# Edge steps of a four-layer graph network regrouped: pairs of edge tile and node block in place of chunks

### What does this kernel compute?

```python
# layer 1: attention over the edges, grouped by destination
xl = (x @ W_l.T + b_l).reshape(N, H, C); xr = (x @ W_r.T + b_r).reshape(N, H, C)
m = leaky_relu(xl[src] + xr[dst] + (edge_attr @ W_e.T).reshape(-1, H, C), 0.2)
logits = einsum('ehc,hc->eh', m, att[0])
ex = exp(logits - segment_max(logits, dst)[dst])
agg = segment_sum(ex / (segment_sum(ex, dst)[dst] + 1e-16) * xl[src], dst)
# layer 2: message network, mean over the destination
m = relu(concatenate([x[src], x[dst]], 1) @ W1 + b1) @ W2 + b2
s = segment_sum(m, dst) / maximum(segment_sum(1, dst), 1)
```

### What does the change do?

The unit becomes a pair of one 128-edge tile and one node block: 512 + 16 = 528 pairs, four of them to a step, 132 steps in all. The four tiles of a step can have four blocks, so TensorE loads four offsets for each step (20 for a loop turn of four steps, as the turn looks one step ahead) where one packed word was decoded. All of a step's work is now addressed by the step: 3 indirect gathers for each step (396 in a loop), rows spilled to memory for each step with the near rows among them. SyncE loads the edge attributes, tile by tile (four DMAs for each step, one before), and the gather indices, which GpSimd copied before. The near one-hots come in two halves of 1024 columns and two steps ahead; the layer 1 sum has four buffers for its operands instead of two. The tables at the start are built for 544 pairs.

```diff
-NQ = NCH + NB
+NPAIR = E // P + NB
+NQ = NPAIR // G
...
-                packed = eng.value_load(bpack[0:1, row, bass.ds(q, 1)], min_val=0, max_val=NB ** PACK - 1)
-                for r in range(a, GS + n):
-                    known[r] = eng.snap(packed // NB ** (r + 1) % NB)
...
+            def bring_places(q, n):
+
+                _, places = nc.values_load_multi_w_load_instructions(
+                    slotB[0:1, bass.ds(q * G, n * G)], engines=(mybir.EngineType.PE,), min_val=0,
+                    max_val=(NB - 1) * P, skip_runtime_bounds_check_because="clipped to the last block in the table")
+                return places
...
+            def places_of(q, s):
+
+                if s == 0:
+                    turn = bring_places(q, GS + 1)
+                    for k in range(GS + 1):
+                        known[k] = turn[k * G:(k + 1) * G]
+                return known[s], known[s + 1]
...
 # gather (GpSimd)
-                                pool.tensor_copy(idx[1 - u][:, :],
-                                                 srcI[:, bass.ds(((2 * t + u) + 1) * IXQ * G, IXQ * G)]) \
-                                    .then_inc(S(f"{layer}_idx"), 1)
...
-                            for j in range(tiles):
+                            for j in range(FAR):
                                 pool.indirect_dma_start(dst(r, j), None, table[:, :],
...
-                with pool.Fori(1, NCH // (2 * IXQ)) as t:
+                with pool.Fori(1, NQ // (NIX * GS)) as t:
...
 # SyncE, for each step of the layer 1 loop
+                for j in range(G):
+                    load(atr[s % GS][:, j * ED:(j + 1) * ED],
+                         attrs_dram[:, bass.ds(tiles[j], 1), :].rearrange("p t k -> p (t k)"), f"l1_attr{s % GS}")
...
+                load(spill_dram[:, bass.ds(q, 1), :].rearrange("p o c -> p (o c)"), g64[s], f"l1_spill{s}")
+                bring_attrs(q + GS - 1, s + GS - 1)
...
 # the layer 1 sum (TensorE)
-                    last = pe.matmul(acc[0:SUMW, bass.ds(b * P, P)], pay[s % SLOTS][:, j, 0:SUMW], oh[s % SLOTS][:, j, :],
+                    last = pe.matmul(acc[0:SUMW, bass.ds(places[j], P)], pay1b[s][:, j, 0:SUMW], oh1b[s][:, j, :],
                                      start=False, stop=True, skip_group_check=True)
...
 # the layer 1 loop (VectorE)
-                onehot_S("l1", q + 1, (s + 1) % GS, i + (s + 1) // GS)
...
-                v.tensor_tensor(prod[:, 0:FAR * C], ga[s % SLOTS][:, 0:FAR * C],
-                                ring[:, bass.ds(c % GS * (G * HID), FAR * C)], ALU.add)
+                v.tensor_tensor(prod[:, :], ga[s % SLOTS][:, 0:G * C], g64[s], ALU.add).then_inc(S("l1_z"), 1)
+                onehot_S("l1", q + 2, (s + 2) % GS, i + (s + 2) // GS, 0)
                 onehot_T("l1", q + 1, (s + 1) % GS, i + (s + 1) // GS, ("l1_ga",), idb[(s + 1) % GS][:, P:P + EC])
...
+                onehot_S("l1", q + 2, (s + 2) % GS, i + (s + 2) // GS, 1)
```

More of the change, by code:

```diff
@@ L22 @@
 NCH = E // EC
-NQ = NCH + NB
+NPAIR = E // P + NB
+NQ = NPAIR // G
 NT = NQ + 4
+NPT = NT * G
 KVOL = 125
@@ L31 @@
 NG = P // H1
-KG = NQ * G // NG
+KG = NPAIR // NG
 TL = KG * P
 EXT = KG // 3
-IXQ = 4
+NKB = -(-KG // 4)
+NIX = 3
 NW = 28
@@ L43 @@
 IDW = P + EC
-PACK = GS + 3
 SUMW = C + H1 + 1
@@ L122, in build @@
         ends = sb("ends", [P, 4])
[L124 to L135, removed]
+        slotB = sb("slotB", [1, NPT], I32)
+        tileB = sb("tileB", [1, NPT], I32)
+        srcI = sb("srcI", [P, NPT], I32)
+        dstK = sb("dstK", [P, NPT])
+        dstL = sb("dstL", [P, NPT])
+        pen = sb("pen", [P, NPT])
+        idx = [sb(f"idx{u}", [P, GS * G], I32) for u in range(NIX)]
         low = sb("low", [P, 9792])
@@ L203, in build @@
         run = carve(adj, at, [TL])
+        spare = [o.rearrange("p b e -> p (b e)").bitcast(F32) for o in ohS]
+        oh1b = oh + [spare[0][:, k * G * P:(k + 1) * G * P].rearrange("p (j n) -> p j n", j=G) for k in range(2)]
+        pay1b = pay + [spare[1][:, k * G * HID:(k + 1) * G * HID].rearrange("p (j c) -> p j c", j=G) for k in range(2)]
         gat = [ring[:, s * G * HID:(s + 1) * G * HID].rearrange("p (j c) -> p j c", j=G) for s in range(GS)]
@@ L237, in build @@
         negw = carve(adj, at, [QA], BF16)
-        col_i = carve(adj, at, [NT], I32)
-        cqb, bqb, selF, begun = (carve(adj, at, [NT]) for _ in range(4))
-        bmin = carve(adj, at, [2, NT + 1], I32)
+        qtB = carve(adj, at, [GA])
+        blkB = carve(adj, at, [GA], I32)
+        begunB = carve(adj, at, [GA, NPT], BF16)
+        selB = carve(adj, at, [GA, NPT])
+        cqb, bqb, dstC, srcF = (carve(adj, at, [NPT]) for _ in range(4))
         idrow = [carve(adj, at, [IDW], BF16) for _ in range(2)]
-        more_p = carve(adj, at, [NT * G])
+        more_p = carve(adj, at, [NPT])
         wkv = carve(adj, at, [2 * C])
@@ L359, in _ @@
             wait_next("steps_made")
[L361 to L375, removed]
@@ L378, in keep, with indices, batches, turn @@
[L378 to L383, removed]
+            def indices(layer, u, batch):
+                load(idx[u][:, :], srcI[:, bass.ds(batch * GS * G, GS * G)], f"{layer}_idx{u}")
+            def batches(body, after):
+                def turn(t, following):
+                    for u in range(NIX):
+                        for s in range(GS):
+                            body((NIX * t + u) * GS + s, s, NIX * t + u)
+                        following(t, u)
+                turn(0, after[0])
+                with sp.Fori(1, NQ // (NIX * GS) - 1) as t:
+                    turn(t, after[0])
+                turn(NQ // (NIX * GS) - 1, after[1])
@@ new lines, in landed, with bring_attrs @@
+            def landed(layer, s, i):
+                sp.wait_ge(S(f"{layer}_rows{s}"), i * (16 * FAR) + 16 * FAR)
+                sp.nop(nofuse=True)
+            attrs_dram = io["edge_attr_16"].rearrange("(t p) k -> p t k", p=P)
+            def bring_attrs(q, s):
+                _, tiles = nc.values_load_multi_w_load_instructions(
+                    tileB[0:1, bass.ds(q * G, G)], engines=(mybir.EngineType.SP,), min_val=0,
+                    max_val=E // P - 1, skip_runtime_bounds_check_because="a count of tiles begun, less one")
+                done(sp, "l1_tr", q - GS)
+                sp.nop(nofuse=True)
+                for j in range(G):
+                    load(atr[s % GS][:, j * ED:(j + 1) * ED],
+                         attrs_dram[:, bass.ds(tiles[j], 1), :].rearrange("p t k -> p (t k)"), f"l1_attr{s % GS}")
@@ new lines, in keep @@
+            def keep(q, s, i):
+                landed("l1", s, i)
+                done(sp, "l1_near", q)
+                sp.nop(nofuse=True)
+                load(spill_dram[:, bass.ds(q, 1), :].rearrange("p o c -> p (o c)"), g64[s], f"l1_spill{s}")
+                bring_attrs(q + GS - 1, s + GS - 1)
+            for u in range(NIX):
+                indices("l1", u, u)
+            sp.wait_ge(S("adj_spill"), 16 * NAB)
+            for q in range(GS - 1):
+                bring_attrs(q, q)
@@ L384, in _ @@
+            batches(keep, (lambda t, u: indices("l1", u, NIX * (t + 1) + u), lambda t, u: indices("l2", u, u)))
             for s in range(GS):
-                sp.wait_ge(S(f"l1_spill{s}"), 16 * NCH // GS)
-                sp.wait_ge(S(f"l1_near_out{s}"), 16 * NQ // GS + (16 if s == GS - 1 else 0))
+                sp.wait_ge(S(f"l1_spill{s}"), 16 * NQ // GS)
+            for s in range(1, GS - 1):
+                sp.wait_ge(S(f"l1_attr{s}"), 16 * G * NQ // GS + 16 * G)
             wait_next("l1_logits")
@@ L404, in _ @@
                 load(adj[:, k * NB * AB:(k + 1) * NB * AB], adj_dram[k], "adj_in")
-            chunks("l2", lambda c, s, i: arrived("l2", s, i))
+            batches(lambda q, s, i: landed("l2", s, i),
+                    (lambda t, u: indices("l2", u, NIX * (t + 1) + u), lambda t, u: None))
             done(sp, "l2_near_ps", NQ)
@@ L451, in gather @@
             def gather(layer, table, dst, used):
-                tiles = FAR
                 def turn(t):
[L457 to L467, removed]
-                                pool.tensor_copy(idx[1 - u][:, :],
-                                                 srcI[:, bass.ds(((2 * t + u) + 1) * IXQ * G, IXQ * G)]) \
-                                    .then_inc(S(f"{layer}_idx"), 1)
[L471 to L476, removed]
+                    for u in range(NIX):
+                        pool.wait_ge(S(f"{layer}_idx{u}"), 16 * t + 16)
+                        for r in range(GS):
+                            q = (NIX * t + u) * GS + r
+                            done(pool, used, q - GS)
+                            if layer == "l1" and not (isinstance(t, int) and t == 0 and u == 0):
+                                pool.wait_ge(S(f"l1_spill{r}"), (NIX * t + u) * 16)
                             pool.nop(nofuse=True)
-                            for j in range(tiles):
+                            for j in range(FAR):
```

(96 more changed lines are left out.)

214 lines of the change are left out of this document (75 added, 139 removed).

### What did one profiled run look like?

How to read it: one execution, slowest core, us unless ns; L and a number is a source line. 1 busy time by engine, 2 the same in 40 slices (tenths; PEclk the granted TensorE clock), 3 DMA queues, 4 the chain that set the end, 5 groups by cost and what they waited for, 6 DMA issues and landing times.

```text
span 2022.7 us, 64940 instructions
## 1 busy us (share of the span) xinstructions
PE 1551.9 (77%) x22236; PEld 1208.7 (60%) x22237; DVE 1340.0 (66%) x2301; ACT 395.0 (20%) x1188; POOL 880.2 (44%) x851
## 2 busy tenths in 40 slices
PE   3566669768778788878707777279999999999866
PEld 1344433346566666666606666268888888888723
DVE  8666665376777777778896777746666666666612
ACT  0255520000000011111203111012222222222200
POOL 1000000068888888888400000157777777666200
PEclk8555579888898898999959999689999999999878
DMA  1000034144444454555303333183333333333300
GB/s 31 6 0 0 0 128 165 50 99 95 98 100 100 99 106 103 103 103 106 70 0 85 99 101 83 36 315 90 89 88 85 88 85 83 84 82 81 125 21 11
DMA packets 243945, 166.43 MB, mean 82 GB/s; under 512 B 154036, under 2 KB 229321, under 8 KB 241868
## 3 DMA queue, kind: packets, MB, share of 16 engines
q10 hardware_dynamic: 161856, 62.57, 13.7%
q1 hardware_dynamic: 57483, 65.68, 9.7%
q0 software_dynamic: 24576, 37.80, 9.0%
HBM read 128.55 MB, written 36.99 MB: 82 GB/s over the span
## 4 chain that ended last, share of the span: by engine, by line
PE 39%; DVE 7%; issue 2%; DMA 2%; ACT 2%; POOL 1%; ACTq 0%; DVEq 0%; SPq 0%; POOLq 0%
PE ps L552 11%; PE ps L562 7%; PE ps L779 7%; PE ps L540 5%; PE ps L812 3%; PE ps L843 3%; DVE adj L1398 1%; DVE adj L1402 1%; PE ps L808 1%; PE ps L519 1%; ACT low L994 1%; POOL adj L479 1%; DMA low<-step_ids 1%; DMA adj<-xl_table,idx 1%; ACT low L1016 0%
## 5 line engine op out<-in xcount | busy, mean ns | idle before, releaser
L552 PE MATMUL ps<-low,adj 128*128 128x64 bf16 x13920 | 486.2, 197 | 89.9 <-DVE adj L1296 83.0
L552 PEld LDWEIGHTS ps<-low,adj 128*128 128x128 bf16 x13920 | 451.0, 101 | 135.4 <-DVE adj L1296 107.6
L479 POOL DMA_INDIRECT adj<-xl_table,idx x384 | 438.4, 1142 | 113.1 <-issue 89.0
L479 POOL DMA_INDIRECT adj<-a_table,idx x384 | 398.9, 1039 | 166.5 <-issue 94.8
L1296 DVE TENSOR_TENSOR adj<-low,adj 128x2048 bf16<-128x2048 f16 x291 | 355.3, 1221 | 1.9
L486 POOL COPY idx<-srcI 128x16 int32<-128x16 int32 x2 | 2.4, 1218 | 723.7 <-DMA xl_table<-adj 406.6
L1302 DVE TENSOR_TENSOR low<-col_f,dstL 128x512 f32<-128x512 f32 x288 | 197.5, 686 | 51.7 <-PE ps L779 45.7
L1498 DVE TENSOR_TENSOR low<-ps,adj 128x384 f32<-128x384 f32 x144 | 80.2, 557 | 200.3 <-PE ps L812 150.6
L779 PE MATMUL ps<-low 128*73 128x128 f32 x1152 | 145.8, 279 | 42.4 <-ACT low L994 42.0
L655 PE MATMUL ps<-low 128*128 128x128 bf16 x768 | 109.0, 295 | 81.0 <-issue 59.4
L562 PE MATMUL ps<-low 128*128 128x128 f32 x1152 | 163.6, 285 | 0.0
(11 more groups left out here) (319 smaller groups left out, 1815.3 us busy)
## 6 DMA issues: line engine op xcount, KB each, us to landing
low<-step_ids ACTq DMA_DIRECT2D x294, 160.0 KB
adjacency<-adj SPq DMA_DIRECT2D x8, 2048.0 KB, 7.5
adj<-adjacency SPq DMA_DIRECT2D x8, 2048.0 KB, 11.0
adj<-xl_rows SPq DMA_DIRECT2D x144, 96.0 KB, 2.0
xl_rows<-adj SPq DMA_DIRECT2D x128, 96.0 KB
adj<-xl_table,idx POOLq DMA_INDIRECT x384
adj<-a_table,idx POOLq DMA_INDIRECT x384
adj<-in_edge_attr_dram ACTq DMA_DIRECT2D x147, 32.0 KB
```

The lines of the kernel that those rows point to most:

```text
L479: pool.indirect_dma_start(dst(r, j), None, table[:, :], bass.IndirectOffsetOnAxis(idx[u][:, r * G + j:r * G + j + 1], 0)) \
L552: last = pe.matmul(kv[s % SLOTS][:, 0:C], ohS[s % SLOTS][:, b, :], table[:, part, b * C:(b + 1) * C], start=b == 0 and part == 0, stop=b = ...
```

### How fast was the old version?

| | before |
|---|---|
| median of 3 runs | 2021.82 us (2018.31 to 2023.88) |
| profiled execution, its own time | 2024.54 us |
| its span | 2022.7 us |
| mean granted clock | 0.872 |
| PE busy | 1551.9 us (77%) |
| VectorE busy | 1340.0 us (66%) |
| GpSimd busy | 880.2 us (44%) |
| ScalarE busy | 395.0 us (20%) |

### What did the forecast say?

Layer 1 was taken as bound by GpSimd's gathers, layer 2 by TensorE. Layer 1 12, layer 1 sum 7, layer 2 13 and scans 5, less 8 for tables, gave 29 us gained: 1993 us, range 1950 to 2030.

### What happened to the run time?

New time over old: 1.0031, so close to no change.

The change makes the kernel slightly slower. Over 20 runs of each kernel the median is 2029.43 us after and 2023.01 us before. The ratio is 1.0031, with a 95% interval of 1.0016 to 1.0045. The profiled execution after has a span of 2023.6 us, 0.9 us more than the one before, at a mean clock of 0.849 (0.872 before).

What follows compares the result with a forecast made beforehand.

Steps and rivals of the forecast that it cites:

- the sum for layer 2: Layer 2 loop, TensorE the limit: 571 us before, 33 x (15.3 + 1.6) is 558 after, 13 us gained.
- The loads at a turn's edge: Layer 2 loop on TensorE: 20 register loads, by proportion from the edge-count loop, cost about 1.7 us a turn.
- The strongest way to the slower side: Register loads cost 2.7 us a turn: layer 1 sum 224 us, layer 2 594 us, layer 1 unchanged, kernel about 2080 us.
- The same loads in the layer 1 sum: Layer 1 sum: 4.06 + 1.7 = 5.8 us a turn, some loads hidden, 190 us to 183, 7 us gained.
- Layer 1: Layer 1 loop, bound by GpSimd's gathers: 572 us from first to last gather falls to 560, 12 us gained.
- The copies: Layer 1 loop: with GpSimd's index copies gone, 396 gathers x 1.44 us take 571 us, against 572 before.
- the term of the sum that was too small: Layer 1 loop: near one-hots in halves may disturb gathers less, taking the loop from 571 us to 560.
- The scans: Scans: a twelfth shorter, 5 us gained.
- The tables at the start: Kernel start: the tables need float matmuls of 512 columns with all else waiting, 8 us lost.

### Why was the prediction wrong?

The forecast was 1993 us, a gain of 29 us, from 2022 us. The median came out at 2029.43 us, inside the range of 1950 to 2030 but on the other side: slower, by a ratio of 1.0031. That it lies in the range is luck, two misses that nearly offset: layer 2 was to gain 13 us and lost 96, and all other stages were to gain 16 us and gained 95.

**The main cause: one address operation for each matmul in layer 2.** With four blocks in a step, each of TensorE's 12 destination matmuls (four tiles, three parts of the table) takes its address from another register or part. For these matmuls the sequencer's address operations rose from 435 to 1596 in the loop, at 46 ns, and a plain step, one without the loads at the start of a loop turn, from 3.84 to 4.46 us. With one address for all four tiles of a step and nothing else changed (edges of later tiles can then fall on the wrong block), the kernel took 1894.9 us (ratio to the kernel before 0.9355), and the loop 551.9 us in place of 684.7. With only this addressing put into the kernel before, by four registers of equal value for each step, it took 2211.9 us (ratio 1.0942); part of that is the loads, which there came in four instructions. All the rest of the change, with the old addressing in layer 2, is worth over 6%. In the layer 1 loop the same operations rose from 435 to 1596 too, at no cost that shows, as that loop goes by GpSimd.

**The step that failed** is the sum for layer 2, "33 x (15.3 + 1.6) is 558: 13 us gained". It took over 15.3 us for four steps from the kernel before, as if TensorE did the same in a step as before. It counted the loads of the new registers (1.6 us a turn) and put their use, an address operation ahead of each matmul, at nothing. That use cost 0.62 us in each step, 82 us in the loop. The terms of the loop, by the timelines (before, four steps from 1604.11 to 1619.99 us are 15.88 us, and a plain one of them 3.84):

| term | us |
|---|---|
| 3 turns of 15.88 us fewer (12 steps) | -48 |
| plain pace 4.46 us for 3.84, 132 steps | +82 |
| the turn's edge: 1.51 us over a plain step for 0.5 us, 33 turns | +33 |
| rest: the lower clock, less 4 us at the loop's start | +29 |
| sum | +96 (measured +96.1) |

The last term is what remains of the loop beyond its turns at the full clock: 684.7 - 33 x 19.35 = 46 us after, against 588.6 - 36 x 15.88 = 17 us before. With one address it is 551.9 - 33 x 16.25 = 16 us. The loop's first turns are slow in every kernel. What is new is that after the change 15 turns, every second one, take 21.6 us in place of 19.4: 33 us in all, in which TensorE's matmuls run at the lower clock for some 5 us after the turn's edge.

**The loads at a turn's edge, where a loop turn of four steps begins, were sized about right for layer 2.** Taken by proportion from the edge-count loop, where 32 registers cost 2.71 us, 20 registers were put at 1.7 us. The edge costs 1.51 us over a plain step. With 5 registers in place of 20 the edge is 0.80 us shorter, and the kernel with one address went from 1894.9 to 1873.6 us. The strongest way to the slower side was named as loads at 2.7 us; it was the wrong one.

**The same loads in the layer 1 sum were sized too high.** A turn of four steps was forecast at 4.06 us of matmuls and 1.7 us of loads, 5.8 us, 7 us gained over the stage. It takes 4.65 us, and the stage fell by 35 us. The loads leave TensorE idle for 0.94 us, and its matmuls fill 3.71 us; the 4.06 was a sum of durations that overlap. TensorE is the limit here: VectorE starts a step's work every 0.94 us, 3.76 us in a turn, and then waits 0.8 us for TensorE.

**Layer 1: the limit was right, the size was not.** The loop was taken as bound by GpSimd's gathers and 12 us were forecast; it gained 40.5 us. By GpSimd's times in the loop the index copies gave 21 us, the gathers 27.5 us (438.4 us busy before, 410.9 after, though they are 12 more), and idle times took back 7 us.
- The copies were taken at their busy time, 21 us, and that is what they cost where they stood. Just ahead of the gathers that use them they cost more: with 33 such copies back on GpSimd the kernel took 2053.4 us in place of 2029.4, and first to last gather was 27.6 us longer. The copies were busy for 11.6 us, and GpSimd idled 20 us more, since the gather behind each copy waits 0.9 us for it.
- The mean gather fell from 1142 to 1038 ns, 41 us over 396; the forecast had 11 us for this, so this is the term of the sum that was too small. Gathers that start while VectorE makes a whole one-hot (one instruction of 2048 columns, 1.22 us) take 1.45 us in the mean before, and 0.95 us when it is idle. Under a half (0.68 us) they take 1.13 us. The Trainium skill (GPSIMD Engine Reference, Specifications) says that GpSimd's memory interface is shared with VectorE, with contention against VectorE instructions in a 2-port mode or with two inputs in SBUF. The trace agrees: with whole one-hots in the kernel after, a gather that began 0.06 us after such an instruction took 1.97 us instead of 0.94. In the kernel after, VectorE's two instructions of 0.42 us show the same. Under the one with both inputs in SBUF, the 15 gathers that started at least 0.2 us before its end took 1.01 to 1.21 us. Under the one with an input in PSUM, 14 such gathers took 0.94 to 0.95 us.

The halves are not all of that second term. With whole one-hots in the kernel after, the mean gather was 1063 ns, well under 1142, and the loop 26.8 us longer, but there the loop waited for TensorE. What gathers take beyond 0.94 us while they start under a one-hot is 0.17 us a gather before, 0.08 after and 0.11 with whole ones: 0.09 of the 0.11 us by which the mean of these gathers fell is time held by one-hots. How much of it comes from halves and how much from where gathers fall among VectorE's instructions stays open; it wasn't tried with GpSimd still the limit.

**The small terms.** The scans were forecast at 5 us gained and gained 7.2. The tables at the start were forecast at 8 us lost, and the stretch up to the first gather is 8.8 us shorter. The 512-column float matmuls took 8.8 us as feared, but the bit-packing chain on VectorE that the change drops had stood in the same place, and the stage's later matmuls ran at the higher clock: the eight of 65 x 512 took 3.81 us where they took 7.03.

### What carries over to other kernels?

When a loop-carried offset is split into several, count the address operations at the use, not only the register loads. Here the 12 short bf16 matmuls of a step started 0.06 us apart when four shared an address and 0.11 us apart with one each, and 9 more operations cost 0.65 us in a step of 3.84. A twelfth less work in each loop was real, and each other stage kept it and more. Price the stream that issues work (sequencer, gather queue, copies in it) beside the work.

### What did the runs show of the hardware that was not expected?

- An address operation of 46 ns can cost more than its length: 9 more ahead of matmuls of 128x128 bf16 lengthened the stretch by 0.65 us, 72 ns each. Ahead of the float matmuls of the sum, which went from 1 to 4 for each step, they cost nothing within the group: from that group to the next it is 1.08 us before and 1.09 us after. With one address for a step the gap just ahead of that group was mostly 0.11 to 0.15 us, where it is 0.22 to 0.23 us in both kernels, so the first of them may cost some 0.1 us; this was not tried apart.
- One load instruction with 20 registers idled TensorE for 1.16 to 1.20 us at an edge of layer 2 and for 0.94 us in the layer 1 sum, four with 5 each for 2.22 us, one with 5 for 0.38 us.
- An indirect gather on GpSimd is held by VectorE to the end of an instruction with both inputs in SBUF: of 207 gathers that started under a one-hot of 1.22 or 0.68 us (from 0.03 us after its start to 0.2 us before its end), 204 ended 0.80 to 0.85 us after it. Gathers that started within 0.02 us of the start of a whole one-hot took the free 0.94 to 0.95 us.
- TensorE's clock. With 1.20 us idle at each edge and plain steps of 3.72 us the granted clock stayed at 0.99. With 1.16 us idle and plain steps of 4.46 us, in which the 12 matmuls are spaced out over 1.3 us, it was 0.92, with stretches at the lower level after every second edge. So the idle edge by itself does not bring it down. Whether the spaced-out matmuls alone do is not shown: with the addressing in the kernel before, where the edge idled 2.22 us, it was 0.93.
- Copies of indices on GpSimd just ahead of the gathers that use them cost over twice their busy time (27.6 us for 11.6), for the gather behind each waited 0.9 us for it.
